# A regrouping scratch laid out strip by strip: long writes, short reads

**Profile.** How to read it: one execution, slowest core, us unless ns; L and a number is a source line. 1 busy time by engine, 2 the same in 40 slices (tenths; PEclk the granted TensorE clock), 3 DMA queues, 4 the chain that set the end, 5 groups by cost and what they waited for, 6 DMA issues and landing times.

```text
span 381.3 us, 12761 instructions
## 1 busy us (share of the span) xinstructions
PE 347.9 (91%) x5800; PEld 299.2 (78%) x5800; DVE 226.5 (59%) x183; ACT 132.4 (35%) x235; POOL 260.8 (68%) x280
## 2 busy tenths in 40 slices
PE   0777799899999999999999999999999989988985
PEld 0766687678788878878888878879888968977875
DVE  4799389999475665769666384657436613610221
ACT  2761453333251515124152424205252515244100
POOL 6777778777777777777777777777777777771000
PEclk9999899999999999999999999999999989999999
DMA  7984224466222631226312352226322632254130
GB/s 190 246 222 119 55 51 108 120 175 152 71 58 65 133 102 51 69 54 135 97 51 71 86 144 59 67 53 130 101 58 71 133 97 55 67 128 105 36 60 1
DMA packets 44602, 36.69 MB, mean 96 GB/s; under 512 B 33325, under 2 KB 38391, under 8 KB 44549
## 3 DMA queue, kind: packets, MB, share of 16 engines
q1 hardware_dynamic: 34169, 17.79, 19.9%
q0 software_dynamic: 8704, 17.84, 18.0%
q10 hardware_dynamic: 1675, 0.26, 0.4%
HBM read 29.67 MB, written 6.20 MB: 94 GB/s over the span
## 4 chain that ended last, share of the span: by engine, by line
PE 79%; DVE 8%; DMA 5%; issue 3%; ACT 2%; SPq 1%; DVEq 0%; ACTq 0%
PE featP L591 17%; PE featP L592 16%; PE workP L624 14%; PE workP L645 11%; PE workP L660 8%; PE featP L607 7%; DVE onehot L435 5%; PE workP L641 4%; DVE hot_lo L450 3%; PE idsP L564 2%; DMA embT<-table 2%; DMA scratch<-gram 1%; DMA w_sb<-table 1%; DMA zT<-scratch 1%; PE workP L673 1%
## 5 line engine op out<-in xcount | busy, mean ns | idle before, releaser
L364 POOL DMA_INDIRECT rows<-table,idx_all x272 | 259.9, 956 | 84.1 <-issue 81.0
L435 DVE TENSOR_TENSOR onehot<-idsP,rowid 125x1536 fp32r<-125x1536 f32 (+4 forms) x115 | 188.2, 1688 | 28.4 <-PE featP L592 27.4
L591 PE MATMUL featP<-onehot,hot_hi 125*128 125x512 f32 (+2 forms) x406 | 145.5, 367 | 14.6 <-DVE hot_lo L450 7.3
L592 PE MATMUL featP<-onehot,hot_lo 125*128 125x512 f32 (+2 forms) x406 | 141.1, 356 | 0.0
L591 PEld LDWEIGHTS featP<-onehot,hot_hi 125*128 125x128 f32 x406 | 78.6, 194 | 25.3 <-DVE hot_lo L450 7.6
L592 PEld LDWEIGHTS featP<-onehot,hot_lo 125*128 125x128 f32 x406 | 78.8, 194 | 7.4
L624 PEld LDWEIGHTS workP<-embT 128*32 128x32 f32 x4096 | 46.9, 109 | 24.3 <-issue 21.5
L624 PE MATMUL workP<-embT 128*32 128x27 f32 x4096 | 57.0, 195 | 8.8 <-issue 2.9
L497 ACT COPY hotT<-featP 128x512 f32<-128x512 f32 (+3 forms) x49 | 22.7, 473 | 95.1 <-PE featP L592 95.1
L645 PE MATMUL workP<-zT,w_sb 126*128 126x256 f32 (+1 forms) x216 | 49.1, 364 | 0.5 <-DMA zT<-scratch 0.4
L521 ACT COPY embT<-hotT 128x512 f32<-128x512 f32 (+1 forms) x44 | 35.7, 876 | 34.5 <-PE workP L624 27.4
(11 more groups left out here) (32 smaller groups left out, 96.1 us busy)
## 6 DMA issues: line engine op xcount, KB each, us to landing
scratch<-gram SPq DMA_DIRECT2D x28, 189.0 KB
rows<-table,idx_all POOLq DMA_INDIRECT x272
zT<-scratch SPq DMA_DIRECT2D x21, 126.0 KB
embT<-table SPq DMA_DIRECT2D x2, 560.0 KB
w_sb<-table SPq DMA_DIRECT2D x2, 560.0 KB
botT<-bottom SPq DMA_DIRECT2D x8, 128.0 KB, 2.4
w_sb<-w SPq DMA_DIRECT2D x1, 1024.0 KB
w_sb<-table SPq DMA_DIRECT2D x2, 448.0 KB
```

The source lines that it names most:

```text
L364: nc.gpsimd.indirect_dma_start(rows[:, slot, m, :], None, tables[(COLD + HOT)[GROUP * g + m]], bass.IndirectOffsetOnAxis(ap=idx_all[:, k, ...
L435: nc.vector.tensor_tensor(onehot[:, j % 3, 0:hi - lo, 0:cols], idsP[0:HP, p % 2, 0:cols].unsqueeze(1).to_broadcast([HP, hi - lo, cols]), r ...
L591: nc.tensor.matmul(acc, hot_hi[n][:, c, :], columns, start=c == 0, stop=False)
L592: last = nc.tensor.matmul(acc, hot_lo[n][:, c, :], columns, start=False, stop=c == CUT[n] - 1)
```

**Old kernel.**

- median of 3 runs: 382.7 us (380.99 to 384.01)
- the profiled execution: 383.29 us, its span 381.3 us
- TensorE matmuls busy: 347.9 us, 91% of the span
- GpSimd busy: 260.8 us, 68%
- VectorE busy: 226.5 us, 59%
- ScalarE busy: 132.4 us, 35%
- DMA packets: 44,602, of them 33,325 under 512 B
- queue q1 (SyncE's transfers): 34,169 packets, 17.79 MB, 19.9% of 16 engines
- idle time of TensorE ended by zT from scratch: 0.4 us matmuls, 1.3 us weight loads

**Computes.**

```python
e = jnp.stack([tbl_0[ids[:, 0]], ..., tbl_25[ids[:, 25]]], axis=1)   # 2048 x 26 x 128
all_emb = jnp.concatenate([bottom_output[:, None, :], e], axis=1)
gram = jnp.einsum('bfd,bgd->bfg', all_emb, all_emb)
z = gram[:, _TRIU_I, _TRIU_J]                                        # 351 pairs
h = jnp.concatenate([z, r_bottom_output], axis=1)
h = jnp.maximum(h @ W_top1 + b_top1, 0.0)
h = jnp.maximum(h @ W_top2 + b_top2, 0.0)
y = h @ W_top3
```

**Modification.** For all chunks but the last, the scratch is ordered by strip first. A strip's write is then 28 pieces, one for each partition, of 27 x n numbers (6,912 bytes for a chunk of two tiles), where it was 28 x 27 pieces of n (256 bytes). A read takes one strip and one third of the pairs: 126 pieces of n numbers, where it was 126 pieces of 4n. There are 12 of them per chunk, where there were 3, and the wait at L645 counts them. The last chunk keeps the old order.

```diff
         def write_products(eng, c, strips):
 
             n = G * len(CHUNKS[c])
-            lines = scratch[c % 2, 0:(NF + 1) * NF * Q * n].rearrange("(i j q g) -> q i j g", j=NF, q=Q, g=n)
+            pattern = "(i j q g) -> q i j g" if c == LAST else "(q i j g) -> q i j g"
+            lines = scratch[c % 2, 0:(NF + 1) * NF * Q * n].rearrange(pattern, j=NF, q=Q, g=n)
             for q in strips:
                 eng.dma_start(lines[q], gram[32 * q:32 * q + NF + 1, :, 0:n]).then_inc(gram_out, 16)
 
...
             eng.wait_ge(gram_out, 16 * Q * (c + 1))
+            if c < LAST:
+                for kt in parts:
+                    for q in range(Q):
+                        at = (q * NF * (NF + 1) + kt * KI * (NF + 1) + 1) * n
+                        src = scratch[c % 2, at:at + KI * (NF + 1) * n].rearrange("(i s x) -> i s x", i=KI, x=n)
+                        eng.dma_start(zT[0:K, kt, q * n:(q + 1) * n], src[:, 0:SHIFTS, :]).then_inc(z_in[c % 2], 16)
+                return
             for kt in parts:
...
                     if y == k == 0:
-                        pe.wait_ge(z_in[c % 2], 16 * 3 * (c // 2 + 1))
+                        pe.wait_ge(z_in[c % 2], 16 * sum(3 if a == LAST else 3 * Q for a in range(c % 2, c + 1, 2)))
                     for kt in range(3):
```

**Predicted.** TensorE, 91% busy, was taken to bound the middle and tail. Nine added issues (7.0 us) less the writes' saving and the slack summed over the chunks to 24 to 31 us lost; predicted 406 us, between 393 and 418.

**After the run.** Run time went up by 9.1%.

The changed kernel is slower: 417.45 us (median of 4 runs, 414.69 to 420.75) against 383.28 us (4 runs, 380.99 to 384.01) beside it, a ratio of 1.0906 with a 95% interval of 1.0809 to 1.1003. In the profiled executions the span went from 381.3 to 412.8 us, 31.5 us more.

A forecast was written before the change was run, and what follows sets the result against it.

The forecast's parts named there:

- the pairs' landing decides: At TensorE's first use of a chunk's pairs (L645): their landing time counts; net, pairs come 3.5 to 4.5 us later.
- nine more issues: Reads on the same queue: nine added issues per chunk, issue time taken as unchanged, 9 x 0.78 = 7.0 us.
- the chunks without slack: First use of the pairs: chunk 5 has no slack, chunks 1, 3, 4 and 6 under 0.7 us.
- The writes' saving: Scratch writes: most of 3,024 short pieces per chunk go, so the 4.82 us landing falls by 2.5 to 3.5 us.
- the loss of chunks 1 and 3 to 6: First use of the pairs: later pairs less the slack cost these chunks some 3 to 4.4 us each.
- chunk 7: Its reads wait for TensorE, not for the writes, so they lose the 7.0 us less 1.0 of slack.
- Chunks 0 and 2: First use of the pairs: with some 3.5 and 2.4 us to spare, they lose 1 to 3 us together.
- the sum of its terms: Whole kernel: the chunks' losses sum to 24 to 31 us; nothing downstream gives it back, TensorE waiting elsewhere for little.
- The point of 406 us: Whole kernel: predicted time 406 us, between 393 and 418, with 0.88 for slower by over 1%.

**Why the prediction fell short.**

The main cause of the measured 417.45 us is the issue of twelve reads per chunk, one after the other at 0.78 us each on SyncE's queue: 9.35 us per chunk where three took 2.35. With the same writes and the same number of short pieces in three reads per chunk the kernel took 378.8 us, and with twelve reads whose issue took mostly 0.39 us it took 391.68 us; both of these read 126 lines in a row, where the pairs lie in 9 groups of 14. To the waits comes a second loss, which the forecast lacked: 8.7 us of matmuls at a low clock behind them.

- That the pairs' landing decides, and that nine more issues at an unchanged 0.78 us are what the change adds: right. From the first read to the start of the last it is 8.62 us in chunk 5, where it was 1.60, so 7.0 us more, as forecast. The place was right too, the first use of the pairs in the chunks without slack. The Trainium skill (DMA: Bandwidth & Descriptors, Rules for kernel authors) tells the author to coalesce many small transfers, since under 64 KB one pays mostly overhead; by this rule the reads, cut from 126 KB to 31.5 KB each, should lose, and the trace agrees with its 10.9 us from first read to use instead of 5.46. The Trainium skill (the same page, Issuing engines are not separate DMA queues) calls the sequencer's time to initiate a DMA usually small relative to the DMA itself; one read takes 0.78 us to issue and 2.27 us to land, but twelve in a row make the issue 8.62 of those 10.9 us.
- The writes' saving was forecast as 2.5 to 3.5 us off the landing of the last write. In chunk 5 that landing fell by 0.77 us only, from 4.82 to 4.05. Another 1.47 us came from where the forecast had nothing, the issue of the four writes, and together they make 2.25 us. A term on the other side was missing as well: the landing of the last read, which fell from 3.82 to 2.27 us. These errors go against each other, and the loss of chunks 1 and 3 to 6, forecast as 3 to 4.4 us each, came out at 2.90, 3.59, 3.66, 3.22 and 4.59 us; that is in part luck. In chunk 7, where 6.0 us were forecast, it was 4.42. Chunks 0 and 2, forecast to lose 1 to 3 us together, lost 1.15, by luck again: chunk 2 waited for no pairs, and most of its 1.14 us are products that took 2.70 us instead of 1.87.
- All losses ahead of the first use add up to 23.5 us. The forecast gave 24 to 31 us as the sum of its terms; as it wrote them (1 to 3, five times 3 to 4.4, and 6.0) they make 22 to 31.
- The step that failed is that sum: it held only time in which TensorE stands still, and took it that nothing else would be lost. After waits of 2.5 to 5.0 us in chunks 3 to 7 the granted clock was 0.51 to 0.76 of 2.4 GHz over the next 5 to 10 us, six matmuls took 2.93 us instead of 1.46 in chunks 3, 4 and 6, and the five stretches behind the waits took 8.7 us more than before. This is shown by keeping TensorE busy ahead of the wait with repeats of a matmul: the clock in these stretches stayed at 1.00, they took 21.9 us instead of 32.1, and the kernel took 408.04 us with the pairs no earlier. How much of the whole time the clock costs is less sure, since the repeats outlasted the wait in three chunks. The Trainium skill (TensorE: Matmul & The Clock Gate, Part 1) says that the clock's default is the throttled state and that activity releases it, with 1.2 and 2.4 GHz as the two levels; the trace agrees, with 2.93 and 1.46 us for the same matmuls.
- The low clock was there to be seen before the change: behind a wait of 0.45 us in chunk 5 the granted clock was 0.66 over 4.77 us, and six matmuls took 2.93 us.
- The point of 406 us was moreover set 23 us above the 382.7 us of before, near the low end of the forecast's own terms. The middle of the stated sum would have given 410 us; with the clock's 8.7 us beside the measured 23.5 it is 32 us, close to the 31.5 us between the spans. The changed kernel also spreads more from run to run, 6 us against 3 us; its slowest run has the lowest mean clock, 0.947, but the other three, at 0.957 to 0.959, still differ by 3.8 us, and what makes them differ is open.

**What to carry to other kernels.**

Count issues, not only packets and bytes: on one queue they come one after the other, and between a write and its reader number times time of one is latency in full; a layout that cuts 3,024 pieces to 112 on one side can still lose if it makes 12 reads of 3. Long writes are worth trying only where the reads can stay few. When a change makes TensorE wait for microseconds, price the stretch behind the wait too, at the lower clock, and look for it in the clock row and in the duration of the same matmuls, not in the idle time. A wait that is already in the profile, however short, can show that price beforehand.

**What the runs showed of the hardware.**

- Reads of 126 pieces were issued one each 0.78 us with their source in 9 groups of 14 lines; with 126 lines in a row one issue took mostly 0.39 us. Three reads of 504 pieces each from lines in a row took 1.36 us together, 0.45 us each: four times the pieces cost hardly more. Four writes of 756 pieces took 4.19 us to issue in chunk 5, of 28 pieces 2.38 us. The landing of the last of them fell far less than its pieces, from 4.82 to 4.05 us.
- Short pieces of 256 bytes, 1,512 per chunk, cost no time that could be seen: with them in three reads no wait at the pairs was left, and the kernel took 378.8 us.
- The granted clock can fall without a wait for data: with the repeats ahead of the wait it was 0.50 from 287 to 289 us, behind products that had run with pauses of 0.25 and 0.42 us.
- While twelve reads are in flight, the small matmuls that form the products ran with pauses in these traces. In chunk 2, which waits for no pairs, the half of the products ahead of the first use took 2.70 us instead of 1.87, most of that chunk's 1.14 us. What holds them up was not tried.
